# Order of two GpSimd instructions in the tile stage: the scaling of the rounded x, and the addition of D to the coming row

## The chip, the cores and the metric

One core of one Trainium2 chip runs the whole kernel. The metric is device time in microseconds (us) of one execution, as the median of several runs; lower is better. The kernel before takes 1510.93 us (median of 3 runs, 1510.59 to 1512.22). Durations are read from one profiled execution of it, which took 1508.18 us and whose trace spans 1506.4 us.

## The reference, cut to what matters

The input x has 32 sequences of 512 steps of 256 features.

```
u  = gelu(x W_u' + b_u) * sigmoid(x W_g' + b_g)
s_t = s_{t-1} A' + (u Bm)_t ;   y_t = s_t Cm' + D         (a scan over time)
x1 = layernorm(x + y)
q(v): blocks of 16 along the last axis, scale = max|v| / 6, v / scale rounded to
      {0, .5, 1, 1.5, 2, 3, 4, 6} with its sign, times scale
h  = silu(q(x1) q(w_gate)') * (q(x1) q(w_up)')            (704 wide)
out = layernorm(x1 + q(h) q(w_down)')
```

Two places of it matter here: x + y contains the vector D, which is the same for every row, and q(x1) ends with a multiplication of the rounded values by the scales of their blocks.

## The kernel before, in words

Three blocks follow each other. The first (scan_block) computes u and a local scan inside chunks of 32 time steps; the second (carry_block) carries the states between the chunks and prepares the weights; the third (tile_block), which begins near 420 us in the trace, does everything behind the scan and is the only one that the change touches.

tile_block works on 128 tiles of 128 rows and 256 features: 32 time steps inside a chunk, by 4 groups of 128 rows. Each engine runs the same program of iterations, one tile per iteration, and the order of instructions inside an iteration is written by hand for each engine. Work is pipelined over tiles: in the iteration of tile n ("mid"), other engines' instructions work on the tile 4 ahead ("new": x + y, and the sums of its first layernorm), 3 ahead ("quant": normalised and rounded to the grid), 2 ahead ("rescaled": the rounded x multiplied by its scales), 1 ahead ("nxt": transposed), 1 behind ("prev": h rounded and rescaled), 2 behind ("old": the down projection), 3 and 4 behind (second layernorm, store). A Python loop unrolls the first iterations, a hardware loop (Fori) runs 12 passes of 8 iterations, and another Python loop unrolls the rest.

Tiles alternate between even and odd time steps. Rows of an even step had D added long before, in scan_block. Rows of an odd step are loaded by SyncE's DMA queue one iteration ahead of the one in which they are "new", and GpSimd (POOL) adds D to them (L1281 to L1284), which it signals with `x_plus_d`; VectorE waits for that signal in add_row (L1627), close to the end of its iteration, before it adds y. So one iteration in two holds such an addition.

In an iteration GpSimd does, in order: the addition of D for an odd row (L1283); in one iteration in four, always one with an odd row, `close()` (L1288), which subtracts the high part of a state from the state, once ScalarE has written the high part (L1511); the multiplication of the rounded x by its scales (L1296), once VectorE has rounded it (L1683); then, once VectorE has rounded h (L159), the multiplication of h by its scales, in a small tail (L1304) and a large part (L1308); the scaling of the next x by its inverse scales (L1314), which ScalarE waits for (L1577); and four tiny instructions for the two layernorms (L1325, L1326, L1329, L1331), whose result ScalarE waits for (L1516) before it starts its own iteration.

VectorE does in this order, where the change may be felt: the second residual (L1609), the scaling of h (L1615, two inputs from SBUF), the low part of the transposed x (L1619), the block maxima of x (L1641), two tiny scale instructions (L1645 and, through a helper, L154), rounding h up (L144, two inputs from SBUF, needs ScalarE's |h| of L1541), a reciprocal (L1653), rounding h back (L159, two inputs from SBUF), and add_row (L1629). TensorE turns the scaled x (L1345) at the start of the iteration after the one in which GpSimd scaled it.

In what follows an iteration is measured from one start of L1304 on GpSimd to the next. Between two of them lie the norms, then what GpSimd does at the head of its next iteration, so each interval holds at most one addition. An interval with an addition and a close() is called a closing one, an interval with an addition alone an adding one, and one without an addition an even one.

Of the kernel before, what the change touches and what calls it, by code (L numbers as in the profile page):

```python
# [21 lines left out]
ALU = mybir.AluOpType  # L22
# [46 lines left out]
def blocks16(ap):  # L69
    return ap.rearrange("p (b e) -> p b e", e=QBLOCK)  # L70


def spread(ap, parts, n):
    return ap.unsqueeze(2).to_broadcast([parts, n // QBLOCK, QBLOCK])
# [941 lines left out]
def tile_block(nc, allocator, sem, bank, w_pair, r_even, ident, Dbc, A2_hi, A2_lo, CC_hi, CC_lo, x_tok,  # L1016
               last_state, h_q, guT_hi, guT_lo, wdT_hi, wdT_lo, wd_tail, x_rows, out_rows):
    with ExitStack() as stack:
# [60 lines left out]
        x_loaded = [sem(f"xd_loaded{k}") for k in range(GROUPS)]  # L1079
        x_plus_d = sem("x_plus_d")  # L1080
# [105 lines left out]
        def group_cols(g):  # L1186
            return slice(g * 2 * P, (g + 1) * 2 * P)

        def even_row(m, k):
            return r_even[:, m, k, :] if isinstance(m, int) else one(r_even[:, bass.ds(m, 1), k, :], "p i d -> p (i d)")  # L1190

        def row(t):

            if t.even:
                return even_row(t.m, t.k)
            return x_first[:, t.k, :] if t.fixed and t.m == 1 else even_row(t.m - 2, t.k)
# [7 lines left out]
        def local(sm, g, half=slice(None)):  # L1204

            if isinstance(sm, int):
                return w_pair[:, sm, half, group_cols(g)]
            pattern = "p i c -> p (i c)" if isinstance(half, int) else "p i h c -> p (i h) c"
            return one(w_pair[:, bass.ds(sm, 1), half, group_cols(g)], pattern)

        def run(eng, iteration):

            for i in range(FIRST + GROUPS, 3 * ROUND_TILES):
                iteration(*divmod(i, ROUND_TILES))
            with eng.Fori(3, PAIRS - 1) as m:
                for at in range(ROUND_TILES):
                    iteration(m, at)
            for i in range((PAIRS - 1) * ROUND_TILES, LAST + GROUPS + 1):
                iteration(*divmod(i, ROUND_TILES))
# [23 lines left out]
        @block.sync  # L1243
        def _(sp):
            def load(t):

                if not t.fixed or t.m > 1:
                    sp.wait_ge(even_stored[t.k], 16 * (t.m - 1))
                sp.dma_start(row(t), one(x_rows[:, t.k, bass.ds(t.time, 1), :], "p j d -> p (j d)"))\
                    .then_inc(x_loaded[t.k], 16)  # L1250

            def iteration(m, at):
                coming, done = Tile(m, at, AHEAD + 1), Tile(m, at, -STORE)
                if coming.live and not coming.even:
                    load(coming)
                if done.live:
                    sp.wait_ge(out_ready, done.n + 1)
                    sp.dma_start(one(out_rows[:, done.k, bass.ds(done.time, 1), :], "p j d -> p (j d)"),
                                 row(done)).then_inc((even_stored if done.even else odd_stored)[done.k], 16)

            run(sp, iteration)
            for k in range(GROUPS):
                sp.wait_ge(even_stored[k], 16 * PAIRS)
                sp.wait_ge(odd_stored[k], 16 * PAIRS)

        @block.gpsimd
        def _(pool):
            pool.wait_ge(entry_lo, 3)
            for r in range(2):
                pool.tensor_copy(dn_tail[:, r, :], h_q[:, INNER - KLAST:INNER]).then_inc(tail_kept, 1)  # L1270
            for const, value in ((eps, EPS * VAR_UNIT), (minus_half, -0.5), (minus_share, -RSTD_UNIT / DIM),
                                 (factors[:, :, 0], RSTD_UNIT)):
                pool.memset(const, value).then_inc(const_ready, 1)
            pool.wait_ge(const_ready, 4)

            def iteration(m, at):
                new, quant, rescaled, prev, late = (Tile(m, at, n) for n in (
                    AHEAD, AHEAD - 1, AHEAD - 2, -1, -JOIN))
                mid = Tile(m, at, 0)
                now = mid.parity  # L1280
                if new.live and not new.even:  # L1281
                    pool.wait_ge(x_loaded[new.k], 16 * new.m)
                    pool.tensor_tensor(row(new), row(new), Dbc[:, :], ALU.add)\  # L1283
                        .then_inc(x_plus_d, 1)  # L1284
                def close():
                    sm, g = new.closes
                    pool.wait_ge(s_new_hi, 2 * sm + g + 1)
                    pool.tensor_tensor(S_lo[:, :, group_cols(g)], local(sm, g), S_hi[:, :, group_cols(g)].bitcast(F32),  # L1288
                                       ALU.subtract).then_inc(s_new_lo, 1)

                if new.live and new.closes is not None and mid.live:
                    close()
                if rescaled.live:

                    pool.wait_ge(x_grid_ready, rescaled.n + 1)
                    pool.tensor_tensor(blocks16(x_q[:, rescaled.parity, :]), blocks16(x_q[:, rescaled.parity, :]),  # L1296
                                       spread(x_unit[:, rescaled.parity, :], P, DIM), ALU.mult).then_inc(x_q_ready, 1)
                if prev.live:

                    pool.wait_ge(h_grid_ready, prev.n + 1)  # L1300
                    if quant.live:
                        pool.wait_ge(x_inv_ready, quant.n + 1)

                    pool.tensor_tensor(blocks16(h_q[:, INNER:KCH * P]), blocks16(h_mag[:, INNER - KLAST:INNER]),  # L1304
                                       spread(h_unit[:, prev.parity, (INNER - KLAST) // QBLOCK:], P, KLAST), ALU.mult)\
                        .then_inc(h_tail_ready, 1)
                    pool.wait_ge(h_tail_ready, prev.n + 1)
                    pool.tensor_tensor(blocks16(h_mag), blocks16(h_mag),  # L1308
                                       spread(h_unit[:, prev.parity, :], P, INNER), ALU.mult).then_inc(h_q_ready, 1)
                elif quant.live:  # L1310
                    pool.wait_ge(x_inv_ready, quant.n + 1)
                if quant.live:

                    pool.tensor_tensor(blocks16(x_grid), blocks16(row(quant)), spread(x_inv, P, DIM),  # L1314
                                       ALU.mult).then_inc(x_scaled, 1)

                if new.live or late.live:
                    n = mid.n + AHEAD + 1
                    which = slice(0 if new.live else 1, 2 if late.live else 1)
                    v, r = var[:, now, which], root[:, which]  # L1320
                    if late.live:
                        pool.wait_ge(var2, late.n + 1)
                    if new.live:
                        pool.wait_ge(var1, new.n + 1)
                    pool.tensor_tensor(r, v, eps[:, which], ALU.add).then_inc(var_plus_eps, 1)  # L1325
                    pool.tensor_tensor(factors[:, which, 1], sums[:, now, which], minus_share[:, which],  # L1326
                                       ALU.mult).then_inc(var_plus_eps, 1)
                    pool.wait_ge(var_plus_eps, 2 * n)
                    pool.tensor_tensor(r, r, minus_half[:, which], ALU.pow).then_inc(rstd_ready, 1)  # L1329
                    pool.wait_ge(rstd_ready, n)  # L1330
                    pool.tensor_tensor(norm[:, now, which, :], factors[:, which, :],  # L1331
                                       r.unsqueeze(2).to_broadcast([P, which.stop - which.start, 2]),
                                       ALU.mult).then_inc(norm_ready, 1)
                if new.live and new.closes is not None and not mid.live:
                    close()

            run(pool, iteration)

        @block.tensor
# [378 lines left out]
```

## Time and profile before

| what | before |
|---|---|
| median of 3 runs (lowest to highest) | 1510.93 us (1510.59 to 1512.22) |
| profiled execution: time, span of the trace | 1508.18 us, 1506.4 us |
| busy share of the span: TensorE, VectorE, ScalarE, GpSimd | 97%, 83%, 61%, 46% |
| granted TensorE clock, mean | 0.996 |
| L1283, addition of D, 60 of its 64 instructions: shortest, median, longest | 734, 742, 749 ns |
| L1296, scaling of the rounded x, 128 instructions: shortest, median, longest | 614, 625, 1290 ns |

A row of a timeline gives the start in us from the span's start, the duration in us, the engine, the line, the operation and what it writes and reads; brackets at its end give the time that the engine sat idle before it and what ended that. A busy share is an average over the whole span; it does not by itself tell which engine sets the time, since engines may wait for each other in a circle.

### The profile page before, as it was taken

Reading aid. Unit: us, or ns where it says so; the run is one execution under the profiler, and the core shown is the slowest. Engines: PE = TensorE matmul, PEld = TensorE weight load, DVE = VectorE, ACT = ScalarE, POOL = GpSimd, SP = SyncE. Lnnn points to the kernel's source line nnn. Section 1 sums busy time; section 2 is a strip of 40 time slices with the busy share of each in tenths; the row PEclk is TensorE's granted clock in tenths of the full one; section 3 lists DMA queues with packets and bytes.
Section 4 is the critical chain, followed back from the end, with each engine's and each line's share of the span. In section 5 each row is a group of like instructions: output and inputs, shape, how many; then the busy total and the mean of one; then the engine's idle time right before and its main releaser. Section 6 shows DMA issues by size and latency. Waiting matters only on the chain.

```text
span 1506.4 us, 29279 instructions
## 1 busy us (share of the span) xinstructions
PE 1465.8 (97%) x8498; PEld 1287.0 (85%) x8498; DVE 1255.4 (83%) x2819; ACT 925.5 (61%) x2099; POOL 688.7 (46%) x1178
## 2 busy tenths in 40 slices
PE   7999999999979999999999999999999999999997
PEld 5787888888868999889898988989898898989986
DVE  4676788886469999999989999998999999999985
ACT  4333443443447676777767676777767677777765
POOL 0101010111046656556665656566565656656564
PEclk9999999999999999999999999999999999999999
DMA  7222233233000000000000000000000000000000
GB/s 166 57 59 66 56 76 78 56 81 74 15 11 12 29 25 22 29 22 24 21 28 24 21 28 21 24 21 28 21 24 27 22 24 21 28 21 24 29 22 26
DMA packets 108081, 55.09 MB, mean 37 GB/s; under 512 B 71680, under 2 KB 107776, under 8 KB 108032
## 3 DMA queue, kind: packets, MB, share of 16 engines
q1 hardware_dynamic: 107344, 54.35, 13.9%
q8 instruction: 25, 0.41, 0.1%
q10 hardware_dynamic: 688, 0.13, 0.1%
q14 instruction: 24, 0.20, 0.0%
HBM read 37.69 MB, written 16.78 MB: 36 GB/s over the span
## 4 chain that ended last, share of the span: by engine, by line
DVE 30%; POOL 17%; issue 15%; ACT 8%; PE 1%; POOLq 0%; DVEq 0%; ACTq 0%; DMA 0%
DVE h_q L159 7%; POOL h_q L1308 6%; POOL x_grid L1314 5%; DVE xT_lo L1619 3%; DVE x_tok L1641 3%; POOL h_q L1304 3%; DVE x_tok L144 2%; DVE x_grid L144 2%; POOL x_tok L1329 2%; ACT bank L1577 2%; DVE x_tok L1688 2%; DVE x_first L1615 2%; DVE x_tok L1645 2%; ACT r_even L1527 2%; DVE x_tok L1653 1%
## 5 line engine op out<-in xcount | busy, mean ns | idle before, releaser
L1353 PE MATMUL bank<-guT_hi,xT_hi 128*128 128x512 f32 (+1 forms) x768 | 298.6, 389 | 0.0
L1353 PE MATMUL bank<-guT_hi,xT_lo 128*128 128x512 f32 (+1 forms) x768 | 287.5, 374 | 0.0
L1353 PE MATMUL bank<-guT_lo,xT_hi 128*128 128x512 f32 (+1 forms) x768 | 286.3, 373 | 0.0
L1304 POOL TENSOR_TENSOR h_q<-h_q,x_tok 128x64 f32<-128x64 f32 x128 | 37.7, 294 | 368.4 <-DVE h_q L159 368.4
L364 POOL TENSOR_TENSOR r_even<-r_even,Dbc 128x1024 f32 (+1 forms) x16 | 41.3, 2580 | 335.2 <-DMA r_even<-in_L_attn_x_dram 335.2
L1308 POOL TENSOR_TENSOR h_q<-h_q,x_tok 128x704 f32<-128x704 f32 x128 | 178.5, 1395 | 10.0
L1468 PE MATMUL bank<-wdT_hi,hT_hi 128*128 128x256 f32 x640 | 180.8, 283 | 2.2 <-ACT hT_lo L1550 2.0
L1468 PE MATMUL bank<-wdT_hi,hT_lo 128*128 128x256 f32 x640 | 181.0, 283 | 0.0
L1468 PE MATMUL bank<-wdT_lo,hT_hi 128*128 128x256 f32 x640 | 180.8, 283 | 0.0
L1353 PEld LDWEIGHTS bank<-guT_lo,xT_hi 128*128 128x128 f32 x768 | 144.8, 189 | 21.9
L1353 PEld LDWEIGHTS bank<-guT_hi,xT_lo 128*128 128x128 f32 x768 | 144.1, 188 | 21.8
L1353 PEld LDWEIGHTS bank<-guT_hi,xT_hi 128*128 128x128 f32 x768 | 144.7, 188 | 18.1
L556 ACT ACTIVATE u<-bank,bias_u 128x512 f32<-128x512 f32 x64 | 44.2, 690 | 176.7 <-PE bank L381 170.7
L1491 ACT ACTIVATE squares<-r_even,x_tok 128x256 bf16 (+1 forms) x248 | 128.3, 517 | 25.8 <-ACT squares L1491 12.3
L1521 ACT ACTIVATE hT_hi<-bank 128x256 fp32r<-128x256 f32 x128 | 49.4, 386 | 133.5 <-POOL x_tok L1331 130.2
L1550 ACT ACTIVATE hT_lo<-bank 128x256 fp32r<-128x256 f32 (+1 forms) x256 | 111.6, 491 | 27.7 <-PE bank L1448 27.7
L1345 PE MATMUL bank<-ident,h_q 128*128 128x128 f32 x768 | 126.3, 274 | 1.5 <-POOL h_q L1308 1.2
L1468 PEld LDWEIGHTS bank<-wdT_hi,hT_hi 128*128 128x128 f32 x640 | 121.5, 190 | 3.5 <-ACT hT_lo L1550 3.4
L1577 ACT ACTIVATE bank<-x_grid 128x256 f32<-128x256 f32 x128 | 49.7, 388 | 118.3 <-POOL x_grid L1314 118.2
L1468 PEld LDWEIGHTS bank<-wdT_hi,hT_lo 128*128 128x128 f32 x640 | 122.2, 191 | 0.0
L1468 PEld LDWEIGHTS bank<-wdT_lo,hT_hi 128*128 128x128 f32 x640 | 121.8, 190 | 0.0
L1296 POOL TENSOR_TENSOR x_q<-x_q,x_tok 128x256 f32<-128x256 f32 x128 | 100.7, 786 | 5.5 <-DVE x_q L1683 2.5
(243 smaller groups left out, 4327.9 us busy)
## 6 DMA issues: line engine op xcount, KB each, us to landing
out_dram<-r_even SPq DMA_DIRECT2D x124, 128.0 KB, 1.7
x_tok<-in_L_attn_x_dram SPq DMA_DIRECT2D x116, 128.0 KB, 3.1
r_even<-in_L_attn_x_dram SPq DMA_DIRECT2D x16, 512.0 KB, 4.3
r_even<-in_L_attn_x_dram SPq DMA_DIRECT2D x60, 128.0 KB, 2.1
w_pair<-in_L_attn_x_dram SPq DMA_DIRECT2D x12, 128.0 KB, 5.2
w_all<-in_L_ffn_w_gate_dram SPq DMA_DIRECT2D x1, 640.0 KB, 5.6
w_all<-in_L_ffn_w_up_dram SPq DMA_DIRECT2D x1, 640.0 KB, 6.2
x_first<-in_L_attn_x_dram SPq DMA_DIRECT2D x4, 128.0 KB, 2.2
```

The lines of the kernel that those rows point to most:

```text
L144: dve.scalar_tensor_tensor(grid, mag, STEP_MIN, grid, ALU.max, ALU.add).then_inc(ready, 1)
L159: dve.scalar_tensor_tensor(mag, mag, STEP_MIN, grid, ALU.max, ALU.subtract, reverse1=True).then_inc(ready, 1)
L1296: pool.tensor_tensor(blocks16(x_q[:, rescaled.parity, :]), blocks16(x_q[:, rescaled.parity, :]), spread(x_unit[:, rescaled.parity, :], P, ...
L1304: pool.tensor_tensor(blocks16(h_q[:, INNER:KCH * P]), blocks16(h_mag[:, INNER - KLAST:INNER]), spread(h_unit[:, prev.parity, (INNER - KLAS ...
L1308: pool.tensor_tensor(blocks16(h_mag), blocks16(h_mag), spread(h_unit[:, prev.parity, :], P, INNER), ALU.mult).then_inc(h_q_ready, 1)
L1314: pool.tensor_tensor(blocks16(x_grid), blocks16(row(quant)), spread(x_inv, P, DIM), ALU.mult).then_inc(x_scaled, 1)
L1345: return pe.matmul(out, block, ident[:, :], start=first, stop=last, is_transpose=True)
L1353: mm = pe.matmul(flat[:, a:b], x[:, kh, :], w[:, kh, a:b], start=i == 0, stop=i == len(todo) - 1)
L1468: pe.matmul(bank[:, FFN, 0:DIM], a[:, c, :], w[:, c, :], start=c == 0 and i == 0, stop=False)
L1491: act.activation(squares[:, :], x, ACT.Square, bias=sums[:, now, which:which + 1], scale=-float(DIM), accum_out=var[:, now, which:which + ...
L1550: act.activation(part, bank[:, b, 0:part.shape[1]], ACT.Copy).then_inc(hT_lo_ready, 1)
L1577: act.activation(x_mag, x_grid, ACT.Abs, scale=ROUND).then_inc(x_mag_ready, 1)
```

## The change

GpSimd's addition of D to a coming odd row, with its wait for the row's load, moves from the head of the iteration to a place behind the scaling of the rounded x. Since close() stands between the two, the addition moves behind close() as well. No instruction is added or taken away, and no other engine's program changes.

```
--- before.py
+++ after.py
@@ -1278,10 +1278,6 @@
                     AHEAD, AHEAD - 1, AHEAD - 2, -1, -JOIN))
                 mid = Tile(m, at, 0)
                 now = mid.parity
-                if new.live and not new.even:
-                    pool.wait_ge(x_loaded[new.k], 16 * new.m)
-                    pool.tensor_tensor(row(new), row(new), Dbc[:, :], ALU.add)\
-                        .then_inc(x_plus_d, 1)
                 def close():
                     sm, g = new.closes
                     pool.wait_ge(s_new_hi, 2 * sm + g + 1)
@@ -1295,6 +1291,10 @@
                     pool.wait_ge(x_grid_ready, rescaled.n + 1)
                     pool.tensor_tensor(blocks16(x_q[:, rescaled.parity, :]), blocks16(x_q[:, rescaled.parity, :]),
                                        spread(x_unit[:, rescaled.parity, :], P, DIM), ALU.mult).then_inc(x_q_ready, 1)
+                if new.live and not new.even:
+                    pool.wait_ge(x_loaded[new.k], 16 * new.m)
+                    pool.tensor_tensor(row(new), row(new), Dbc[:, :], ALU.add)\
+                        .then_inc(x_plus_d, 1)
                 if prev.live:
 
                     pool.wait_ge(h_grid_ready, prev.n + 1)
```

## Rows read from the trace of the kernel before

**Rows 1.** The page, parts 1 and 4: busy time, and the chain that ended last by engine
```profile
PE 1465.8 (97%) x8498; PEld 1287.0 (85%) x8498; DVE 1255.4 (83%) x2819; ACT 925.5 (61%) x2099; POOL 688.7 (46%) x1178
...
DVE 30%; POOL 17%; issue 15%; ACT 8%; PE 1%; POOLq 0%; DVEq 0%; ACTq 0%; DMA 0%
```

**Rows 2.** Waits, 600 to 1400 us: who waited for whom, total us, times, longest
```profile
POOL h_q L1304 <- DVE h_q L159: 277.7, 97, 3.7
```

**Rows 3.** Timeline of GpSimd: starts of L1304, which bound the intervals
```profile
795.21 0.29 POOL L1304 TENSOR_TENSOR h_q<-h_q,x_tok 128x64 f32<-128x64 f32 x1 [3.60 <-DVE h_q L159]
...
803.53 0.29 POOL L1304 TENSOR_TENSOR h_q<-h_q,x_tok 128x64 f32<-128x64 f32 x1 [2.28 <-DVE h_q L159]
...
1009.80 0.29 POOL L1304 TENSOR_TENSOR h_q<-h_q,x_tok 128x64 f32<-128x64 f32 x1 [3.74 <-DVE h_q L159]
...
1018.61 0.29 POOL L1304 TENSOR_TENSOR h_q<-h_q,x_tok 128x64 f32<-128x64 f32 x1 [1.91 <-DVE h_q L159]
...
1026.61 0.30 POOL L1304 TENSOR_TENSOR h_q<-h_q,x_tok 128x64 f32<-128x64 f32 x1 [3.60 <-DVE h_q L159]
...
1034.59 0.29 POOL L1304 TENSOR_TENSOR h_q<-h_q,x_tok 128x64 f32<-128x64 f32 x1 [2.31 <-DVE h_q L159]
```

**Rows 4.** Timelines of GpSimd, ScalarE and VectorE, even interval from 1018.61
```profile
1022.38 0.62 POOL L1296 TENSOR_TENSOR x_q<-x_q,x_tok 128x256 f32<-128x256 f32 x1
...
1023.88 0.80 ACT L1541 ACTIVATE h_q<-x_first 128x704 f32<-128x704 f32 x1
...
1024.71 0.89 DVE L144 SCALAR_TENSOR_TENSOR x_first<-h_q,x_first 128x704 f32<-128x704 f32 x1
```

**Rows 5.** Timelines of the three engines, closing interval from 1009.80
```profile
1013.46 0.74 POOL L1283 TENSOR_TENSOR r_even<-r_even,Dbc 128x256 f32 x1
1014.63 1.50 POOL L1288 TENSOR_TENSOR S_lo<-w_pair,S_hi 128x512 fp32r<-128x512 f32 x1 [0.42 <-ACT S_hi L1511]
1016.09 0.61 POOL L1296 TENSOR_TENSOR x_q<-x_q,x_tok 128x256 f32<-128x256 f32 x1
...
1015.58 0.80 ACT L1541 ACTIVATE h_q<-x_tok 128x704 f32<-128x704 f32 x1
...
1014.09 0.89 DVE L1615 SCALAR_TENSOR_TENSOR x_tok<-x_tok 128x704 f32<-128x704 f32 x1
...
1016.10 0.64 DVE L1645 TENSOR_SCALAR x_tok<-x_tok 128x16 f32<-128x16 f32 x1
1016.65 0.16 DVE L154 TENSOR_SCALAR x_tok<-x_tok 128x16 f32<-128x16 f32 x1
1016.73 0.88 DVE L144 SCALAR_TENSOR_TENSOR x_tok<-h_q,x_tok 128x704 f32<-128x704 f32 x1
...
1017.69 0.84 DVE L159 SCALAR_TENSOR_TENSOR h_q<-h_q,x_tok 128x704 f32<-128x704 f32 x1
```

**Rows 6.** Timelines of GpSimd and VectorE, adding interval from 1026.61
```profile
1030.32 0.74 POOL L1283 TENSOR_TENSOR r_even<-r_even,Dbc 128x256 f32 x1
1031.01 1.27 POOL L1296 TENSOR_TENSOR x_q<-x_q,x_tok 128x256 f32<-128x256 f32 x1
...
1030.89 0.92 DVE L1615 SCALAR_TENSOR_TENSOR x_tok<-x_tok 128x704 f32<-128x704 f32 x1
...
1032.50 0.18 DVE L1645 TENSOR_SCALAR x_tok<-x_tok 128x16 f32<-128x16 f32 x1
```

**Rows 7.** Timelines of GpSimd and VectorE where a loop pass starts, interval from 795.21
```profile
799.29 0.74 POOL L1283 TENSOR_TENSOR r_even<-r_even,Dbc 128x256 f32 x1 [0.36 <-issue]
799.98 1.28 POOL L1296 TENSOR_TENSOR x_q<-x_q,x_tok 128x256 f32<-128x256 f32 x1
...
799.65 1.13 DVE L1615 SCALAR_TENSOR_TENSOR x_tok<-x_tok 128x704 f32<-128x704 f32 x1
```

**Rows 8.** Instructions of x_q, who waited for them; of S_lo, what GpSimd waited for (us, times)
```profile
PE bank L1362: 2.0, 1
...
ACT S_hi L1511: 12.3, 31
```

More of the change, by code:

```diff
@@ L1280, in iteration @@
                 now = mid.parity
[L1281 to L1284, printed above, removed]
                 def close():
@@ L1297, in iteration @@
                                        spread(x_unit[:, rescaled.parity, :], P, DIM), ALU.mult).then_inc(x_q_ready, 1)
+                if new.live and not new.even:
+                    pool.wait_ge(x_loaded[new.k], 16 * new.m)
+                    pool.tensor_tensor(row(new), row(new), Dbc[:, :], ALU.add)\
+                        .then_inc(x_plus_d, 1)
                 if prev.live:
```

## The prediction, made before the changed kernel ran

> **What bounds the kernel now.** I read the page first. TensorE is busy for 97% of the span, and a reader could stop there; but the chain that ended last runs through VectorE for 30%, GpSimd for 17% and ScalarE for 8%, through "issue" for 15%, and through TensorE for 1% [rows 1]. In the tile stage the engines go round in a circle, and TensorE follows. I then read the waits: GpSimd's longest by far is L1304 for VectorE's rounded h (L159), 277.7 us over 97 tiles, 2.9 us each [rows 2]. So GpSimd has idle time in every iteration; what matters is where in it an instruction stands. The timeline gives the circle: GpSimd's L1304 to L1331, ScalarE's L1521 to L1541, VectorE's L144, L1653 and L159, and again L1304.
>
> The intervals between starts of L1304 repeat to 0.02 us. An even one is 1026.61 - 1018.61 = 8.00, an adding one 1034.59 - 1026.61 = 7.98, a closing one 1018.61 - 1009.80 = 8.81 [rows 3]. I counted over the whole stage: of 127 intervals 31 are closing ones (30 of them 8.81 to 8.83, the first 8.65), which agrees with the 31 times that L1288 waited for ScalarE [rows 8], and 12 adding ones stand at the start of a pass of the loop and last some 0.34 longer (803.53 - 795.21 = 8.32; 11 are 8.31 to 8.37, the first 8.15) [rows 3]. Lengthening one kind by d thus costs d times its count, as nothing behind it makes up for it: the even interval behind a closing one is 8.00, as long as one elsewhere.
>
> What ends the circle differs. In an even interval VectorE's L144 starts 0.03 us after ScalarE's L1541 ends (1023.88 + 0.80 = 1024.68, start 1024.71) [rows 4]: ScalarE is last there. In a closing one L1541 ends at 1016.38 and L144 starts only at 1016.73, right behind VectorE's own L1645 and L154 [rows 5]: VectorE is last there, and any delay on it between 1016.1 and 1018.5 lengthens the circle.
>
> **How GpSimd and VectorE get in each other's way.** Three places show it. L1645 takes 0.18 where GpSimd is idle [rows 6] and 0.64 in the closing interval, where it ends 0.04 after GpSimd's L1296 (1016.74 against 1016.70) [rows 5]: it was held until then. L1296 takes 0.62 alone [rows 4] and 1.27 beside VectorE's L1615, ending 0.47 behind it (1032.28 against 1031.81) [rows 6]: it was held in turn. And at the start of a loop pass L1615 takes 1.13 against 0.89 [rows 5, 7]; it began behind L1283, and it was served before L1296, which GpSimd had started at 799.98 and which ended 0.48 behind it. So a scaling or addition on GpSimd and a VectorE instruction of these kinds exclude each other, and of two that wait the earlier is served first. The hand-over comes some 0.14 us before the recorded end: 799.65 + 1.13 - 0.89 = 799.89, against 800.03 for L1283 [rows 7].
>
> The Trainium skill's page "SBUF — State Buffer", section "SBUF: two separate sides", says the same as a rule: the port pair that VectorE and GpSimd share is an exclusive lock, taken for a whole instruction by whichever starts first, against VectorE instructions in a two-port mode or with two SBUF inputs. The rows above agree (0.64 against 0.18, 1.27 against 0.62). Its table of rules advises putting the one off the critical path second, and by that rule the moved addition is ill placed in a closing interval.
>
> **The change part by part.** Nothing is added or removed: 64 additions of 0.74 us and their waits move behind L1296, and where there is a close() behind that too. SyncE's queue isn't touched; the rows are loaded an iteration ahead.
>
> *The earlier x_q.* In an adding interval L1296 can start some 0.07 behind where L1283 started, and be done about 1.2 us sooner. I take 0 for it: only one wait of an instruction is put down to x_q in the whole trace, 2.0 us on TensorE [rows 8].
>
> *Adding intervals inside a pass (20).* Now L1296 runs from about 1030.38 to 1031.00, L1615 follows it and holds back the addition, which ends 0.12 later behind L1615 than L1296 did (0.74 - 0.62), 1032.40, before L1645 at 1032.50 [rows 6]. I take 0. What waits for the addition is VectorE's add_row, behind L159, 2 us later.
>
> *Adding intervals at the start of a pass (12).* GpSimd's first instruction comes 0.36 late ("issue") and holds L1615 for 1.13 - 0.89 = 0.24 [rows 7]. L1296 in its place is 0.12 shorter, so L1615 starts 0.12 sooner: -12 x 0.12 = -1.4 us. The bounds are 0 and the whole excess of the interval, -12 x 0.34 = -4.1.
>
> *Closing intervals (31).* Today the addition ends at 1014.20, while GpSimd would wait until 1014.63 for ScalarE's S_hi anyway [rows 5]: it is free. Behind the change that cover is gone. L1288 and L1296 stay where they are (both are set by S_hi and by L1615), and the addition starts as L1296 ends, near 1016.66, and wants the port for 0.74, until 1017.26 with the hand-over counted. There VectorE stands with L1645 (held since 1016.10), L154 (1016.65), L144 (1016.73) and L159 (1017.69) back to back [rows 5]. By the loop-start rows the one held longest, L1645, goes first; L154 follows 0.01 ahead of the addition, and L144 0.07 behind it. So I let the addition in ahead of L144: L144 starts at 1017.26 instead of 1016.73, 0.53 later, 0.61 if L154 is held too (it is 0.08 long on the engine); I take 0.57. L159 and so L1304 move by as much. The trace has no GpSimd instruction waiting at such a string, so the bounds are 0 (no exclusion here) and 0.74 (the whole addition).
>
> The price is 31 x 0.57 = 17.7, the sum 17.7 - 1.4 = +16.3 us. On the profiled execution that is 1508.18 + 16.3 = 1524.5; the median of the runs lies 2.75 above that execution, so the forecast for the median is 1527.2. L1288's own wait and the add_row behind L159 (from 1018.5) leave it unchanged: the addition is then done by 1017.6.
>
> **Rivals.** *VectorE keeps the port through L144.* Its three instructions follow without a gap, which speaks for it; that a waiting one was served at the first hand-over [rows 7] speaks against. L144 ends at 1017.61, the addition 0.59 later (0.47 as in [rows 6], plus 0.12) at 1018.20, free at 1018.06; L159 waits from 1017.69: 0.37. 31 x 0.37 - 1.4 = +10.1: 1521.0.
>
> *GpSimd keeps the port.* L1296 followed L1288 at 1016.09 while L1645 came at 1016.10, so this can't be excluded. Then L1645, due at 1016.74 - 0.18 = 1016.56, waits until 1017.26: 0.70. 31 x 0.70 - 1.4 = +20.3: 1531.2.
>
> *No slower.* The addition runs beside the tiny L154 and beside L144 without holding them, its place is free as it was in front of close(), and what remains is the gain at the loop's start: -1.4, 1509.5; if L1296 there is not late at all, since its operands don't depend on the loop's count, up to -4.1, 1506.8. It decides from a price below 1.4 / 31 = 0.05 per closing interval. Against it: L1615, of L144's kind, was held by this very addition [rows 7].
>
> **How the numbers follow.** Addition ahead of L144: 0.50, 1525 to 1529. Behind L144: 0.22, 1521. GpSimd first: 0.13, 1531. No slower: 0.15, of which 0.07 for more than 0.2% faster (3.0 us, about what a measurement of this kernel can tell from no change) and 0.08 within it. The first three are all slower by more than 0.2%: 0.85. For 8 in 10 the range takes in these three, 1518 to 1534; the upper end is the whole 0.74 (31 x 0.74 = 22.9, 1533.8).
>
> **What would show it.** After the change closing intervals should be 9.3 to 9.4 us, with L144 starting some 0.5 to 0.6 later behind L1296's end than now, or L159 with a gap of 0.4 in front of it (first rival), or L1645 above 1.2 us (second). Even intervals should stay at 8.00, adding ones at 7.99, loop starts fall from 8.32 to about 8.2; L1296 should be 0.62 everywhere and L1283 near 1.3 in adding intervals. The forecast is wrong if closing intervals stay at 8.81, or if the intervals behind them become shorter than 8.00, which would mean that TensorE and not the circle sets the pace.

## The result

The changed kernel takes 1521.99 us (median of 5 runs, 1520.51 to 1526.05) against 1510.59 us for the kernel before in the same comparison. The ratio is 1.0096 with a 95% interval of 1.0081 to 1.0111: slower by 14.5 us, 12.2 to 16.8. The two medians by themselves lie 11.4 us apart, a little below that interval; the sum over the trace, further down, gives 14.1 us in the intervals. The profiled execution took 1520.51 us with a span of 1518.7 us, against 1508.18 and 1506.4 before.

The page's busy times and its chain by engine, which answer to [rows 1], of the changed kernel:

```profile
PE 1476.6 (97%) x8498; PEld 1286.8 (85%) x8498; DVE 1267.2 (83%) x2819; ACT 923.4 (61%) x2099; POOL 687.4 (45%) x1178
...
DVE 31%; POOL 16%; issue 15%; ACT 8%; PE 1%; POOLq 0%; DVEq 0%; ACTq 0%; DMA 0%
```

The shares hardly move, so they would not have found the cause; VectorE is 12 us busier with the same 2819 instructions, which says that some of them last longer. The circle of VectorE, GpSimd and ScalarE still makes up the chain. The time is found in the intervals between starts of GpSimd's L1304, as in [rows 3]; first a loop start, then an even interval, a closing one and an even one of the changed kernel:

```profile
999.62 0.29 POOL L1304 TENSOR_TENSOR h_q<-h_q,x_tok 128x64 f32<-128x64 f32 x1 [3.60 <-DVE h_q L159]
...
1007.78 0.29 POOL L1304 TENSOR_TENSOR h_q<-h_q,x_tok 128x64 f32<-128x64 f32 x1 [2.24 <-DVE h_q L159]
...
1015.89 0.30 POOL L1304 TENSOR_TENSOR h_q<-h_q,x_tok 128x64 f32<-128x64 f32 x1 [3.72 <-DVE h_q L159]
...
1025.26 0.29 POOL L1304 TENSOR_TENSOR h_q<-h_q,x_tok 128x64 f32<-128x64 f32 x1 [1.75 <-DVE h_q L159]
...
1033.24 0.29 POOL L1304 TENSOR_TENSOR h_q<-h_q,x_tok 128x64 f32<-128x64 f32 x1 [3.60 <-DVE h_q L159]
```

The loop start lasts 8.16 instead of 8.32, the closing interval 1025.26 - 1015.89 = 9.37 instead of 8.81, the even one behind it 7.98 instead of 8.00. The even interval right behind a loop start is longer than the others in both kernels: 1015.89 - 1007.78 = 8.11 here, 811.65 - 803.53 = 8.12 before. Summed over the stage:

| stretch of the span (us) | before | after | difference |
|---|---|---|---|
| up to the first L1304 | 449.37 | 447.69 | -1.7 |
| 31 closing intervals | 273.15 | 290.27 | +17.1 |
| 32 adding intervals, 12 of them loop starts | 259.56 | 257.39 | -2.2 |
| 64 even intervals | 510.79 | 509.99 | -0.8 |
| behind the last L1304 | 13.53 | 13.36 | -0.2 |
| span | 1506.4 | 1518.7 | +12.3 |

What happens in the closing interval is in the timelines of GpSimd and VectorE, as in [rows 5]. In the changed kernel close() is L1284, the scaling of x is L1292 and the addition L1296:

```profile
1020.70 1.50 POOL L1284 TENSOR_TENSOR S_lo<-w_pair,S_hi 128x512 fp32r<-128x512 f32 x1 [1.11 <-ACT S_hi L1511]
1022.18 0.61 POOL L1292 TENSOR_TENSOR x_q<-x_q,x_tok 128x256 f32<-128x256 f32 x1
1022.76 0.75 POOL L1296 TENSOR_TENSOR r_even<-r_even,Dbc 128x256 f32 x1
...
1022.17 0.65 DVE L1645 TENSOR_SCALAR x_tok<-x_tok 128x16 f32<-128x16 f32 x1
1022.74 0.16 DVE L154 TENSOR_SCALAR x_tok<-x_tok 128x16 f32<-128x16 f32 x1
1022.82 1.44 DVE L144 SCALAR_TENSOR_TENSOR x_tok<-h_q,x_tok 128x704 f32<-128x704 f32 x1
```

L1645 and L154 last as long as before. L144 starts 0.06 behind the addition and lasts 1.44 instead of 0.88. Its wait is inside its own duration: 1022.82 + 1.44 - 0.88 = 1023.38 is when it could begin, 0.13 before the addition's recorded end at 1023.51. All 31 closing intervals show this, with L144 at 1.43 to 1.44. And close() now shows an idle time of 1.11 ahead of it instead of 0.42: the time in which the addition used to run at no cost.

In the adding interval the two change places, as in [rows 6]:

```profile
1037.06 0.62 POOL L1292 TENSOR_TENSOR x_q<-x_q,x_tok 128x256 f32<-128x256 f32 x1
1037.64 1.39 POOL L1296 TENSOR_TENSOR r_even<-r_even,Dbc 128x256 f32 x1
```

Now it is the addition that waits for L1615, 1.39 against 0.74 alone, and the profile shows no engine that waits for it. At the start of a loop pass, as in [rows 7]:

```profile
1003.57 0.62 POOL L1292 TENSOR_TENSOR x_q<-x_q,x_tok 128x256 f32<-128x256 f32 x1 [0.23 <-DVE x_q L1683]
...
1004.06 0.89 DVE L1615 SCALAR_TENSOR_TENSOR x_tok<-x_tok 128x704 f32<-128x704 f32 x1
```

L1615 is back at 0.89 from 1.13.

### The profile page after: what moved, and what is told of

Its sections match the earlier page's. It is cut to its first block, busy times and chain, and to the rows that moved or that the text cites. A ratio compares the mean times of both kernels' runs of the same rounds, so it can differ in the third digit from the quotient of the medians.

```text
span 1518.7 us, 29279 instructions
## 1 busy us (share of the span) xinstructions
PE 1476.6 (97%) x8498; PEld 1286.8 (85%) x8498; DVE 1267.2 (83%) x2819; ACT 923.4 (61%) x2099; POOL 687.4 (45%) x1178
## 4 chain that ended last, share of the span: by engine, by line
DVE 31%; POOL 16%; issue 15%; ACT 8%; PE 1%; POOLq 0%; DVEq 0%; ACTq 0%; DMA 0%
DVE h_q L159 7%; POOL h_q L1308 5%; POOL x_grid L1314 5%; DVE x_tok L144 4%; DVE xT_lo L1619 3%; DVE x_tok L1641 3%; POOL h_q L1304 2%; POOL x_tok L1329 2%; DVE x_grid L144 2%; ACT bank L1577 2%; DVE x_tok L1688 2%; DVE x_first L1615 2%; DVE x_tok L1645 2%; ACT r_even L1527 2%; DVE x_tok L1653 1%
## 5 line engine op out<-in xcount | busy, mean ns | idle before, releaser
L1304 POOL TENSOR_TENSOR h_q<-h_q,x_tok 128x64 f32<-128x64 f32 x128 | 37.5, 293 | 360.4 <-DVE h_q L159 360.4
L1345 PE MATMUL bank<-ident,h_q 128*128 128x128 f32 x768 | 129.5, 278 | 5.4 <-POOL h_q L1308 1.8
L1345 PEld LDWEIGHTS bank<-ident,h_q 128*128 128x128 f32 x768 | 89.1, 142 | 17.8 <-issue 12.1
```

Source lines behind the costliest of these rows:

```text
L1345: return pe.matmul(out, block, ident[:, :], start=first, stop=last, is_transpose=True)
```

## The experiments

**Is the spread of the start a part of the change?** The kernel before once more.

> The kernel before, profiled once more. In the two profiles the changed kernel reached its first L1304 1.7 us sooner (447.69 against 449.37) and its even intervals are 0.01 us shorter each, 0.8 us in all; the change touches neither. Theory (spread from run to run): here the first L1304 comes anywhere from 447 to 451 us, while the closing intervals stay at 8.81 and the 12 adding intervals at the start of a loop pass at 8.32. Rival (the change did it): 449.4 again to 0.3 us.

Measured: first L1304 at 449.48, closing intervals 8.81, loop starts 8.31, all 64 even ones 510.77. By this run alone the rival stands. The other profiles decide for the start: up to their first L1304 the runs x5, x8 and x9 below execute the same instructions, and reach it at 449.02, 446.66 and 444.76. So 1.7 us is within the spread of the 420 us before the tile stage, and not the change's. For the 0.01 us per even interval the theory fails: before gave 510.79 and 510.77, and x2 and x7, which keep the old order in adding intervals, 510.66 and 510.82; after, x1, x4, x5 and x9, with the new order there, 509.79 to 509.99. x8 has the new order too and gave 510.51, near the old. So that it comes with the new order is likely and not shown, and what makes it stays open.

**One part alone.** The condition under which the addition keeps its old place (x1), or takes its new one (x2):

```
 x1, ahead of close():           if new.live and not new.even and (new.closes is not None and mid.live):
 x1, behind the scaling of x:    if new.live and not new.even and not (new.closes is not None and mid.live):
 x2: the two exchanged
```

> The new order only in adding intervals; where there is a close() the addition stands ahead of it as before. Theory (the whole loss is the addition beside VectorE's string of L154 and L144 in closing intervals, and the loop starts gain): closing intervals 8.81, loop starts 8.15, so 12 x 0.18 = 2.2 us faster than before. Rival (the loss is in the lateness of the addition in every odd row): adding intervals above 7.99 and a time above that of before.

> The new order only where there is a close(). Theory: closing intervals 9.36, loop starts 8.32 again, 31 x 0.55 = 17.1 us slower than before, more than the whole change. Rival (the two parts depend on each other, say as a longer closing interval makes later ones shorter): less than 15 us slower.

The two runs were compared with a median of 1506.55 us for the kernel before. x1 took 1503.94 us, ratio 0.9984 (0.9974 to 0.9995), 2.4 us faster: the 12 loop starts came to 8.14 and closing intervals to 8.80. Its adding intervals sum to 257.36, 2.2 us less than before, as in the changed kernel (257.39). x2 took 1521.52 us, ratio 1.0095 (1.0076 to 1.0114); its closing intervals sum to 290.19, 17.0 us more, its loop starts are back at 8.31. The sums of the traces tell it more sharply than the ratios, since the start of each execution wanders by some us. The parts add up: 17.0 - 2.2 = 14.8, against 17.1 - 2.2 = 14.9 of the whole change. The loss is all in the 31 closing intervals, and the other half of the change alone is a small gain.

**How long the addition is.** In closing intervals only, the addition is cut to half its columns; the other 128 columns of those rows go without D:

```
+                    n = P if new.closes is not None and mid.live else DIM
-                    pool.tensor_tensor(row(new), row(new), Dbc[:, :], ALU.add)\
+                    pool.tensor_tensor(row(new)[:, 0:n], row(new)[:, 0:n], Dbc[:, 0:n], ALU.add)\
                         .then_inc(x_plus_d, 1)
```

> The changed kernel, with the addition in closing intervals cut to the first 128 of 256 columns (the other columns go without D). Theory (L144 waits for the addition to end): the addition takes about 0.18 + 128 x 0.0022 = 0.46 instead of 0.74, L144 is held 0.28 instead of 0.56, closing intervals near 9.08, 31 x 0.28 = 9 us less than the changed kernel. Rival (a fixed price for changing hands, or for one more GpSimd instruction ahead of the wait for h): closing intervals stay at 9.36.

Measured: 1514.71 us, ratio 1.0055 (1.0037 to 1.0074); closing intervals 9.07, in sum 9.2 us less than in the changed kernel. Timelines of GpSimd and VectorE:

```profile
1020.78 0.48 POOL L1297 TENSOR_TENSOR r_even<-r_even,Dbc 128x128 f32 x1
...
1020.85 1.16 DVE L144 SCALAR_TENSOR_TENSOR x_tok<-h_q,x_tok 128x704 f32<-128x704 f32 x1
```

The addition is 0.27 shorter and L144 0.28 shorter than in the changed kernel. L144 waits for the end of the addition, and the interval shown follows it one to one (9.09 against 9.37). No fixed price shows.

**What of the addition holds L144.** Four fills of 20 columns of a spare tile in its place (x5), then twelve of 6 (x8, shown). Those rows go without D, and an addition of 2 columns ahead of close() takes over the wait for the row's load:

```
+                    if new.closes is not None and mid.live:
+                        for r in range(12):
+                            fill = pool.memset(blank[:, 4 + 6 * r:10 + 6 * r], 1.0)
+                        fill.then_inc(x_plus_d, 1)
...                  (else: the addition as in the changed kernel)
```

> The changed kernel; in closing intervals four fills of 20 columns that read nothing from SBUF stand in the place of the addition (those rows go without D), and a 2-column addition ahead of close() carries the wait for the load. Theory (GpSimd's reading of SBUF is what holds L144, whose two inputs come from SBUF): L144 takes 0.88 to 0.95 and closing intervals are 8.81 to 8.90, although GpSimd is as busy there as with a short addition. Rival (any GpSimd instruction that touches SBUF holds it): L144 0.3 to 0.5 longer, intervals 9.1 to 9.3.

> As x5_fill_instead, but with twelve fills of 6 columns, since its four took only 0.26 us together and ended 0.17 us into L144, too early to tell the theories apart. Twelve should take some 0.6 to 0.8 us. Theory (only GpSimd instructions that read SBUF hold L144): L144 0.88 to 0.95. Rival (any GpSimd instruction there holds it): L144 held until 0.14 before the fills end, 1.2 to 1.4 us. By either, L1645 and L154, which write to SBUF at once with GpSimd, may end as late as the fills.

x5 took 1505.57 us, ratio 0.9990 (0.9978 to 1.0002), with closing intervals at 8.81 and L144 at 0.88. But its four fills took 0.26 us in all and ended 0.17 into L144; with a hand-over 0.13 before that end, a hold would have lengthened L144 by some 0.04 only, little to build on alone. x8 tells more (one execution, 1503.05 us; its rows count here, not its time). Its fills are L1300, its L1645 is L1653:

```profile
1012.66 0.47 POOL L1300 MEMSET blank<- 128x6 f32 x12
...
1012.12 1.04 DVE L1653 TENSOR_SCALAR x_tok<-x_tok 128x16 f32<-128x16 f32 x1
1012.67 0.50 DVE L154 TENSOR_SCALAR x_tok<-x_tok 128x16 f32<-128x16 f32 x1
1012.75 0.88 DVE L144 SCALAR_TENSOR_TENSOR x_tok<-h_q,x_tok 128x704 f32<-128x704 f32 x1
```

The fills end at 1013.13, 0.38 into L144, and L144 lasts 0.88. The two tiny instructions end 0.03 and 0.04 behind the fills, so those are held. The closing interval stays at 8.81. So fills, which only write, do not hold L144 as the addition does, which reads from SBUF as well. The Trainium skill's page "SBUF — State Buffer", section "Who interferes with whom", states this distinction for a VectorE instruction with two SBUF inputs; these rows agree (0.88 beside the fills, 1.44 beside the addition). But twelve short instructions differ from one long one in more than the reading, so one more run is needed.

**Short instructions that read.** Four additions of 20 columns in place of the fills:

```
+                            fill = pool.tensor_tensor(blank[:, 4 + 20 * r:24 + 20 * r], Dbc[:, 0:20], Dbc[:, 20:40],
+                                                      ALU.add)
```

> As x5_fill_instead, with four additions of 20 columns of D to D in place of the fills: the same string of short GpSimd instructions, but reading SBUF. They should take some 0.6 us together. Theory (reading SBUF holds L144, for as long as the port is taken): L144 held for part or all of them, 1.1 to 1.4 us, closing intervals 9.0 to 9.3. Rival (what held L144 was one long instruction that could not be parted; short ones let it in): L144 at most 1.0 and intervals below 8.95.

These rows go without D too. One execution, 1505.95 us. The first row merges GpSimd's four additions; below it stand the second and third by themselves. L1638 is add_row, L1313 what was L1304:

```profile
1013.38 2.18 POOL L1300 TENSOR_TENSOR blank<-Dbc 128x20 f32<-128x20 f32 x4
...
1013.58 0.87 POOL L1300 TENSOR_TENSOR blank<-Dbc 128x20 f32<-128x20 f32 x1
...
1014.41 0.96 POOL L1300 TENSOR_TENSOR blank<-Dbc 128x20 f32<-128x20 f32 x1
...
1015.52 0.29 POOL L1313 TENSOR_TENSOR h_q<-h_q,x_tok 128x64 f32<-128x64 f32 x1
...
1013.45 0.92 DVE L144 SCALAR_TENSOR_TENSOR x_tok<-h_q,x_tok 128x704 f32<-128x704 f32 x1
...
1014.45 0.84 DVE L159 SCALAR_TENSOR_TENSOR h_q<-h_q,x_tok 128x704 f32<-128x704 f32 x1
...
1015.70 0.42 DVE L1638 SCALAR_TENSOR_TENSOR r_even<-bank,r_even 128x256 f32 x1 [0.41 <-POOL blank L1300]
```

Neither was right in full. L144 was held only 0.04, as the rival said: it came in behind the first addition. But the interval is 9.00, as the theory said, since the second addition then had to wait for L144 and the third for L159. The four took 2.18 us, L1313 starts behind them, 0.23 after L159's end (1015.29) instead of 0.08, and add_row waited 0.41 for their signal. Now x5 can be read: its last fill and the first addition here, both of 20 columns, end 0.17 into L144, and L144 takes 0.88 in every closing interval of x5 and 0.92 or more in those of x9. And these additions waited for L144 and L159, while x8's fills ran on beside L144. What holds L144, then, is a GpSimd instruction that reads from SBUF; filling alone does not. In this string the two engines take turns, instruction by instruction, and the wait moves to GpSimd. Who is next can't be read off the recorded starts: the third addition starts 0.04 ahead of L159 and yet goes behind it, and in x8 all twelve fills went ahead of L1653, which had started 0.54 before them.

**A better order.** The addition one iteration earlier, in even intervals (x6), and with it the scaling of x ahead of close() (x3):

```
 sync:    coming, done = Tile(m, at, AHEAD + 2), Tile(m, at, -STORE)     (the row's load, one iteration earlier)
 gpsimd:  (x3: the scaling of x ahead of close())
          coming = Tile(m, at, AHEAD + 1)
          if coming.live and not coming.even:
              pool.wait_ge(x_loaded[coming.k], 16 * coming.m)
              pool.tensor_tensor(row(coming), row(coming), Dbc[:, :], ALU.add).then_inc(x_plus_d, 1)
...       (cut: the addition of D to "new", which this replaces)
```

> The addition of D one iteration earlier (in an even interval, behind the scaling of x; the row's load one iteration earlier too), and in a closing interval the scaling of x ahead of close(). Theory (what costs in a closing interval is whatever of GpSimd falls beside L1645 to L144): the scaling of x then runs ahead of L1615, close() from L1615's end to near 6.32 us behind L1304, L1645 takes 0.17 instead of 0.64, and L144 starts when ScalarE's L1541 lets it, 0.32 sooner: closing intervals near 8.49, loop starts 8.15, so 31 x 0.32 + 12 x 0.18 = 12 us faster than before, near 1498. Rival (the closing interval is as long as ScalarE's S_hi makes it): 8.81, and 2 us faster by the loop starts alone.

> The addition of D one iteration earlier, in even intervals behind the scaling of x (the load one iteration earlier too); close() stays ahead of the scaling of x. Theory: no addition is left in closing intervals, but L1645 is still held by the scaling of x, so they stay at 8.81; loop starts 8.15; even intervals, with the addition behind L1615, stay at 7.99: 2.2 us faster than before. Rival (taking the addition out of closing intervals gives time by itself, or costs in even ones): closing intervals under 8.75 or even ones over 8.05.

x3 took 1495.02 us against 1506.55, ratio 0.9930 (0.9913 to 0.9947): 10.5 us faster than before, and the fastest of all runs here. Timelines of GpSimd, VectorE and ScalarE in a closing interval (close() is L1284, the scaling of x L1290, L1645 is L1646, ScalarE's L1541 is L1542):

```profile
1003.90 0.62 POOL L1290 TENSOR_TENSOR x_q<-x_q,x_tok 128x256 f32<-128x256 f32 x1
1004.90 1.53 POOL L1284 TENSOR_TENSOR S_lo<-w_pair,S_hi 128x512 fp32r<-128x512 f32 x1 [0.37 <-ACT S_hi L1512]
...
1006.38 0.17 DVE L1646 TENSOR_SCALAR x_tok<-x_tok 128x16 f32<-128x16 f32 x1
...
1006.69 0.89 DVE L144 SCALAR_TENSOR_TENSOR x_tok<-h_q,x_tok 128x704 f32<-128x704 f32 x1
...
1005.86 0.80 ACT L1542 ACTIVATE h_q<-x_tok 128x704 f32<-128x704 f32 x1
```

L1646 takes 0.17, and L144 starts 0.03 after ScalarE's L1542 ends (1006.66): ScalarE is last now, as in an even interval. The 31 closing intervals average 8.52. The page's chain of this run has changed hands; the second row is that of x6:

```profile
PE 66%; DVE 3%; POOL 2%; ACT 1%; issue 1%; POOLq 0%; DVEq 0%; ACTq 0%
...
PE 59%; DVE 6%; POOL 3%; issue 2%; ACT 2%; POOLq 0%; ACTq 0%; DVEq 0%
```

The closing intervals sum to 9.0 us less (264.14 against 273.15), and TensorE now leads the chain. It would be tempting to read from this that the shorter circle has met TensorE's own work as a second bound. But x6 has a chain that TensorE leads as well, with closing intervals as long as before. So the chain does not show it, and whether x3 is near such a bound stays open.

x6, the early addition alone, took 1507.15 us against 1507.71, ratio 0.9995 (0.9979 to 1.0011): closing intervals 8.82, loop starts 8.16. As expected, nothing is won by taking the addition out of closing intervals while the scaling of x still holds L1645; the 1.8 us of the loop starts (12 times 8.31 - 8.16) are too little for these runs to show.

**The scaling of x ahead of close(), with the addition where it was:**

> The order of before, but with the scaling of x ahead of close(). Theory: L1615 comes ahead of the scaling of x, which pushes close() from about 5.04 to 5.61 us behind L1304, and close() then ends near 6.9 and holds L1645 as the scaling of x does now: closing intervals 8.80 to 8.90, no change in time. Rival (it is the scaling of x alone that holds L1645): L1645 0.17, closing intervals near 8.5, 10 us faster.

1507.60 us, ratio 1.0004 (0.9988 to 1.0019), closing intervals 8.81. Timelines of GpSimd and VectorE:

```profile
1012.95 1.29 POOL L1288 TENSOR_TENSOR S_lo<-w_pair,S_hi 128x512 fp32r<-128x512 f32 x1
...
1013.63 0.64 DVE L1645 TENSOR_SCALAR x_tok<-x_tok 128x16 f32<-128x16 f32 x1
```

close() ends at 1014.24 and holds L1645 just as the scaling of x did. Which of the two stands there is all the same; what counts is that one does. x3 needs both of its edits: each alone (x6, x7) gives nothing that the runs can tell.

## Why the prediction was right, and where it was not

*The circle.* Right. The even interval behind a closing one is 7.98 and not 8.00, but x1, whose closing intervals are 8.80, has 7.98 there too, so nothing is made up for behind the longer ones. x4 passed 0.28 of L144 on to the interval one to one (9.37 to 9.09 in the one shown), and x1 and x2 add up.

*The closing intervals.* The forecast was 0.57 each, 17.7 us, with the addition let in ahead of L144 and behind L154; measured 0.55, 17.1 us, in that order. The rival that VectorE keeps the port through L144 falls by L144's 1.44; the one that GpSimd keeps it falls by L1645, 0.65 and not 1.2; the one without exclusion falls by both. One sign does not show as the prediction put it: L144's recorded start is no later, 0.03 behind the end of the scaling of x in both kernels, and the whole delay is inside its duration. And its rule that of two that wait the earlier is served first held here for L1645, but not in x8 and x9. The changed kernel's median, 1521.99, happens to lie beside the 1521.0 of the first rival, but its mechanism is not in the trace.

*The loop starts.* The step had the right sign and was mis-sized: -1.4 forecast, -1.9 measured (12 times 8.309 - 8.147). It took the scaling of x to start as late as the addition had, with "issue" ahead of it. It starts at 3.95 us behind L1304 in the pass shown and not at 4.08, so L1615 wasn't held at all (0.89) where a hold of 0.12 was forecast. Of the 0.24 that L1615 lost, twice what the step allowed, the interval got 0.16: ScalarE's L1541, which reads what L1615 writes, starts 5.43 us behind L1304 instead of 5.60, and VectorE's L144 0.03 behind the end of L1541 in both kernels. So the step's one-to-one passage from L1615 to the interval did not hold either. The adding intervals inside a pass were costed at 0 and are 0.01 shorter, 0.2 us in all.

*The earlier x.* Costed at 0. The 64 even intervals are 0.8 us shorter in sum, and x1 shows the same with the new order in adding intervals alone; no step of the sum had it, and its cause is open.

*The median.* 1527.2 was forecast and 1521.99 measured, inside the range of 1518 to 1534. Of the 5.2 us, 0.6 is the closing intervals, 0.8 all adding intervals, 0.8 the even ones; 0.3 is that the kernel before now stands at 1510.59. The other 2.7 are not in the intervals, which sum to 17.1 - 2.2 - 0.8 = +14.1 where the medians differ by 11.4. There the step failed that carried the sum over to a median as if the rest of an execution were fixed: the twelve profiles reach the first L1304 anywhere from 444.76 to 450.88, and the kernel before, run 17 and 25 times beside the experiments, had medians of 1506.55 and 1507.71, not 1510.93. The ratio agrees better than the medians: +14.5 us (12.2 to 16.8), against +14.1 in the intervals and +16.3 forecast. That the median fell inside the range owes something to the range being wide, 16 us.

## What to carry to other kernels

An instruction on an engine with idle time is free only at a place where nothing that it excludes is on the path: here the same addition costs nothing ahead of close(), nothing where it waits for L1615, and 0.55 of its 0.75 us just ahead of L144. Before moving one, list what the other engine runs at the new place, and which of it reads twice from SBUF or shows durations that swing. And where engines go round in a circle, an average share says little about the price; here the interval between two starts of one instruction, counted by kind, gave nearly all of it.

## What the runs showed of the hardware that was not expected

A held VectorE instruction shows no idle time in front of it and no releaser: all of the wait is inside its duration (1.44 against 0.88), and the mean of a group, which mixes held and free ones, hides it. Fills on GpSimd stretched VectorE's tiny one-input instructions (L154 from 0.16 to 0.50, ending 0.04 behind the fills), which x8's expectation had allowed for, while the two-input L144 right behind them started at 1012.75, with the fills still running, and lasted its usual 0.88. And four short reading additions took 2.18 us in turn with VectorE, three times the one long addition that they stood for (0.75).
